# The setup stage of a two-layer kernel, reordered: filter rows before context rows, spectra among the context tiles, biases added by a matmul

## What was changed

The row products of the filter follow the hidden layer directly, and the context tiles come behind them. Six of the twelve spectra run between context tiles, the other six after. `Wp2` is loaded before the context and split on GpSimd; VectorE takes over the hidden layer's high halves. The two long bias vectors are loaded on 128 partitions, rounded in the upper 64 and replaced by the remainder in the lower 64, and added to each product by one more matmul against a constant 1/64. ScalarE evicts filter rows with the window as its scale; the context's layer norm is centre times gain, then rstd and shift, both on VectorE, from PSUM. W2a and W1b parts are loaded one behind each context store; W1a and the first two parts of W1b at the end. The bias rows become columns by one-row matmuls with the identity. The wait for the swapped spectra moves from the start of the first stage to the piece that reads them.

```diff
...
         g1c, be1c, b1c = (sb(n, [P, KC if n != "b1c" else NF]) for n in ("g1c", "be1c", "b1c"))
+        mean = sb("mean_of_rows", [2 * HALF, P], F32R)
+        brow = sb("bias_rows", [2 * HALF, 2, D])
+        brow_split = sb("bias_rows_split", [2 * HALF, 2, D], F32R)
...
+        row_ps = bps + ps
...
-        HID = [(f, m) for f in range(KH) for m in range(L // 512)]
+        HID = [(f, m) for m in range(L // 512) for f in range(KH)]
...
             sp.dma_start(a_col[:, :], bcast(T["a"])).then_inc(s_in, 16)
+            m_wp2.load(sp)
+            for n, v in enumerate(("bp2", "b_in")):
+                sp.dma_start(brow[:, n, :], bcast(T[v], 2 * HALF)).then_inc(s_brl, 16)
             m_win.load(sp)
             m_ct.load(sp)
-            for n in vec:
-                sp.dma_start(vec[n][:, :], bcast(T[n])).then_inc(s_vec, 16)
-            m_wp2.load(sp)
-            sp.dma_start(bp2[:, :], bcast(T["bp2"])).then_inc(s_bp2, 16)
             m_dft.load(sp)
...
             m_inv.load(sp)
+            for n in vec:
+                sp.dma_start(vec[n][:, :], bcast(T[n])).then_inc(s_vec, 16)
...
+            for m in range(LT):
+                store_windowed(sp, m)
+            sp.wait_ge(s_pad, 32)
+            for n in range(RB):
+                sp.wait_ge(s_st[n], 16 * (LT // RB))
+            def load_piece(n):
+                ph, p = PC[n]
+                if n >= RG:
+                    sp.wait_ge(s_spec, n - RG + 1)
+                r = 2 * EDGES[p] + 2 - ph
+                sp.dma_start(gin[:, n % RG, :], gpad[r:r + 2 * P - 1:2, :]).then_inc(s_gin[n % RG], 16)
+            def store_z(n):
                 sp.wait_ge(s_zlo, n + 1)
                 r = rows[n]
                 sp.dma_start(zhi[n * P:n * P + r, :], zh[0:r, n % RZ, :].bitcast(F32)).then_inc(s_zst[n % RZ], 16)
                 sp.dma_start(zlo[n * P:n * P + r, :], zl[0:r, n % RZ, :].bitcast(F32)).then_inc(s_zst[n % RZ], 16)
+            for n in range(RG):
+                load_piece(n)
+            sp.wait_ge(s_flo, 1)
+            for ph, r in enumerate(ZPH):
+                sp.dma_start(fz[r:2 * r, ph, :].bitcast(F32), fz_lo[0:r, ph, :]).then_inc(s_fz, 16)
+                sp.dma_start(fz[2 * r:3 * r, ph, :].bitcast(F32), fz[0:r, ph, :].bitcast(F32)).then_inc(s_fz, 16)
+            for n in range(ZT - 3):
+                store_z(n)
+                if n < KC:
+                    sp.dma_start(w2a[n], T["W2a"][n * P:(n + 1) * P, :]).then_inc(s_w2a[n], 16)
+                else:
+                    m_w2.load(sp, (n - 2,) if n < 6 else ())
+            for n in range(RG, RG + 4):
+                load_piece(n)
+            store_z(ZT - 3)
             sp.wait_ge(s_mm, ZT)
...
+            m_w1.load(sp, (0,))
+            for n in range(RG + 4, 2 * NP):
+                load_piece(n)
+            store_z(ZT - 2)
+            m_w1.load(sp, (1,))
+            store_z(ZT - 1)
+            m_w2.load(sp, (0, 1))
+            for q in range(NP // 2):
+                swap(sp, q)
             for n in range(RZ):
                 sp.wait_ge(s_zst[n], 32 * len(range(n, ZT, RZ)))
...
+            for k in range(KH):
+                m_wp2.split_lo(pool, k, on=nc.gpsimd)
+            ln0.pool(pool, 0)
+            for n in range(ZT):
                 r, k = rows[n], n % 2
                 pool.wait_ge(s_mv, n + 1)
                 nc.gpsimd.tensor_scalar(veps[0:r, k:k + 1], mv[0:r, k, 1:2], 1.0, EPS, ALU.mult, ALU.add)\
...
                 pool.wait_ge(s_veps, n + 1)
                 nc.gpsimd.tensor_tensor(rstd[0:r, k:k + 1], veps[0:r, k:k + 1], const[0:r, 0, 0:1], ALU.pow)\
                   .then_inc(s_rstd, 1)
...
+            def context_hi(k):
+                m_win.split_hi(act, k)
+                m_ct.split_hi(act, k)
+            def windowed(m):
+                act.wait_ge(s_row, m + 1)
+                if m >= RB:
+                    act.wait_ge(s_st[m % RB], 16 * (m // RB))
+                nc.scalar.activation(wh[:, m % RB, :], row_ps[m % RP][:, :], ACT.Copy, scale=win_l[:, m:m + 1])\
+                  .then_inc(s_wh, 1)
...
-                act.wait_ge(s_gb, 2 * n + 2)
+                act.wait_ge(s_n, n + 1)
...
+            for n in range(NH - 2):
                 hidden(n)
...
+                if n < KH:
+                    m_wp2.split_hi(act, n)
+            act.wait_ge(s_brl, 32)
+            nc.scalar.activation(brow_split[:, :, :], brow[:, :, :], ACT.Copy).then_inc(s_brh, 1)
+            act.wait_ge(s_win, 1)
+            context_hi(0)
+            hidden(NH - 2)
+            windowed(0)
+            context_hi(1)
+            hidden(NH - 1)
+            windowed(1)
+            context_hi(2)
+            windowed(2)
+            context_hi(3)
+            windowed(3)
+            windowed(4)
             m_dft.split_hi(act, 0)
             act.wait_ge(s_fraw, 32)
             nc.scalar.activation(fz[0:ZPH[0], :, :], fz_lo[:, :, :], ACT.Copy).then_inc(s_fhi, 1)
+            windowed(5)
             m_inv.split_hi(act, 0)
+            windowed(6)
+            windowed(7)
+            act.wait_ge(s_cols, 48)
             for n in range(ZT):
                 z_hi(n)
...
+                if 2 <= n < 2 + RG // 2:
+                    piece_hi(2 * n - 4)
+                    piece_hi(2 * n - 3)
+                if n >= 7:
+                    g1_copy(2 * n - 14)
+                    g1_copy(2 * n - 13)
+            for n in range(RG):
+                piece_hi(RG + n)
+            for f in range(4, NF):
+                m_w2.split_hi(act, f)
+            for n in range(0, RG, 2):
+                g1_copy(RG + n)
+                g1_copy(RG + n + 1)
+                if n < KC:
+                    m_w1.split_hi(act, n)
+                    m_w1.split_hi(act, n + 1)
+            for f in range(4):
+                m_w2.split_hi(act, f)
...
         @block.vector
         def _(dve):
             nc.vector.memset(zero[:, :], 0.0).then_inc(s_zero, 1)
+            nc.vector.memset(mean[:, :].bitcast(F32), 1.0 / HALF).then_inc(s_mean, 1)
             m_wp1.split_lo(dve, 0)
             m_pet.split_lo(dve, 0)
             dve.wait_ge(s_ea, 1)
             nc.vector.tensor_scalar(arg[:, :], negl[:, :], ea[:, 0:1], None, ALU.mult).then_inc(s_arg, 1)
...
+            def hidden_split(n):
                 f, m = HID[n]
+                dve.wait_ge(s_silu, n + 1)
+                nc.vector.tensor_copy(hp[0][:, f, m * 512:(m + 1) * 512], ps[n % R][:, :]).then_inc(s_hhi, 1)
                 dve.wait_ge(s_hhi, n + 1)
                 nc.vector.tensor_tensor(hp[1][:, f, m * 512:(m + 1) * 512], ps[n % R][:, :],
                                         hp[0][:, f, m * 512:(m + 1) * 512].bitcast(F32),
                                         ALU.subtract).then_inc(s_hlo, 1)
+            def context_lo(k):
+                m_win.split_lo(dve, k)
+                m_ct.split_lo(dve, k)
             def z_stats(n):
                 r, k = rows[n], n % 2
                 dve.wait_ge(s_mm, n + 1)
...
+                if n >= 2:
+                    dve.wait_ge(s_n, n - 1)
+                nc.vector.bn_stats(stats[0:r, k, :], zps[k][0:r, :]).then_inc(s_zstat, 1)
                 dve.wait_ge(s_zstat, n + 1)
                 nc.vector.bn_aggr(mv[0:r, k, :], stats[0:r, k, :]).then_inc(s_mv, 1)
...
+            def z_centre(n):
                 r, k = rows[n], n % 2
                 if n >= RZ:
                     dve.wait_ge(s_zst[n % RZ], 32 * (n // RZ))
+                dve.wait_ge(s_mv, n + 1)
+                nc.vector.scalar_tensor_tensor(z1[0:r, n % RZ, :], zps[k][0:r, :], mv[0:r, k, 0:1], vec["g_ln"][0:r, :],
+                                               ALU.subtract, ALU.mult).then_inc(s_zc, 1)
+            def z_affine(n):
+                r, k = rows[n], n % 2
+                dve.wait_ge(s_zc, n + 1)
                 dve.wait_ge(s_rstd, n + 1)
...
+                at = z1[0:r, n % RZ, :]
+                nc.vector.scalar_tensor_tensor(at, at, rstd[0:r, k:k + 1], vec["beta_ln"][0:r, :],
+                                               ALU.mult, ALU.add).then_inc(s_n, 1)
             def z_lo(n):
                 r = rows[n]
...
                 nc.vector.tensor_tensor(zl[0:r, n % RZ, :], z1[0:r, n % RZ, :], zh[0:r, n % RZ, :].bitcast(F32),
                                         ALU.subtract).then_inc(s_zlo, 1)
...
+            def piece_lo(n):
                 dve.wait_ge(s_ghi, n + 1)
                 nc.vector.tensor_tensor(gl[:, n % RG, :], gin[:, n % RG, :], gh[:, n % RG, :].bitcast(F32),
                                         ALU.subtract).then_inc(s_glo, 1)
...
+            for n in range(NH - 2):
+                hidden_split(n)
+            dve.wait_ge(s_brh, 1)
+            low = slice(HALF, 2 * HALF)
+            nc.vector.tensor_tensor(brow_split[low, :, :], brow[low, :, :], brow_split[low, :, :].bitcast(F32),
+                                    ALU.subtract).then_inc(s_brs, 1)
+            context_lo(0)
```

(207 more changed lines are left out.)

112 lines of the change are left out of this document (14 added, 98 removed).

## What the kernel has to compute

```python
z = z @ W_in + b_in                                   # z: context, 16 x 77 rows of 512
zn = _layernorm(z, g_ln, beta_ln)
fz = jnp.fft.rfft(zn, n=2 * L, axis=1)                # L = 1024
h = jax.nn.silu(pe @ Wp1 + bp1) @ Wp2 + bp2           # 1024 x 128 -> 640 -> 512
window = jnp.exp(-jnp.arange(L, dtype=jnp.float32) * jnp.exp(a[0]))
wfh = jnp.fft.rfft(window[:, None] * h, n=2 * L, axis=0)
cwhz = jnp.fft.irfft(wfh[None] * fz, n=2 * L, axis=1)[:, :L]
dcwhz = cwhz[:, idx]                                  # every second row
xr = _ffn(x, g1, be1, W1a, b1a, W1b, b1b)             # layernorm, 512 -> 1024 -> 512, residual
y = _ffn(xr * dcwhz, g2, be2, W2a, b2a, W2b, b2b)
```

## Where the time went without the edit

| | before |
|---|---|
| median of 3 runs | 2466.68 us (2465.21 to 2468.33) |
| the profiled execution's own time | 2466.03 us |
| its span | 2464.3 us |
| TensorE busy | 2385.8 us (97% of the span) |
| VectorE busy | 1486.5 us (60%) |
| ScalarE busy | 951.2 us (39%) |
| GpSimd busy | 541.7 us (22%) |
| first product of the first feed-forward stage starts at | 147.27 us |

### Its profile

The page is one execution under the profiler, slowest core; times in us unless marked ns, Lnnn a source line. Parts: engine busy times, 40 slices in busy tenths (PEclk is TensorE's granted clock), DMA queues, the critical chain, the costliest instruction groups (busy, mean ns, idle before and its releaser), DMA issues.

```text
span 2464.3 us, 30854 instructions
## 1 busy us (share of the span) xinstructions
PE 2385.8 (97%) x10706; PEld 1953.7 (79%) x10706; DVE 1486.5 (60%) x2671; ACT 951.2 (39%) x1540; POOL 541.7 (22%) x588
## 2 busy tenths in 40 slices
PE   6889999999999999999999999999999999999997
PEld 4568888888888888788888888888788888888886
DVE  6568899998999998566666666665531221122121
ACT  4344444444444444343333433333442222222221
POOL 3312111121211120233433443442110110110011
PEclk9989999999999999999999999999999999999999
DMA  4731112111121112322222222222320110111011
GB/s 175 242 85 43 43 57 67 44 42 42 42 70 55 42 42 103 136 103 86 86 102 85 87 101 85 94 94 95 115 52 1 34 34 6 28 34 26 8 17 18
DMA packets 88129, 167.55 MB, mean 68 GB/s; under 512 B 13796, under 2 KB 14284, under 8 KB 88070
## 3 DMA queue, kind: packets, MB, share of 16 engines
q1 hardware_dynamic: 78342, 141.55, 16.7%
q0 software_dynamic: 9728, 25.24, 4.5%
HBM read 97.18 MB, written 66.28 MB: 66 GB/s over the span
## 4 chain that ended last, share of the span: by engine, by line
PE 85%; DVE 3%; ACT 3%; issue 2%; DMA 0%; SPq 0%; POOL 0%; ACTq 0%; POOLq 0%; DVEq 0%
PE ffn_acc L771 40%; PE ffn_up L220 39%; PE ffn_side L220 4%; PE ffn_side L779 2%; DVE a_ta L1099 1%; DVE a_tb L1095 1%; ACT a_zs L980 1%; ACT tokens L973 1%; DVE ffn_xTl L820 0%; ACT ffn_xTh L801 0%; ACT ffn_up L789 0%; PE ffn_side L1350 0%; DMA a_zn<-zlo 0%; ACT ffn_hidh L795 0%; ACT spectra L191 0%
## 5 line engine op out<-in xcount | busy, mean ns | idle before, releaser
L771 PE MATMUL ffn_acc<-weights,ffn_hidh 128*128 128x512 f32 x2560 | 878.0, 392 | 1.0 <-DVE weights L197 1.0
L806 DVE TENSOR_TENSOR ffn_hidl<-ffn_up,ffn_hidh 128x512 fp32r<-128x512 f32 x384 | 263.3, 686 | 712.7 <-ACT ffn_hidh L795 712.7
L771 PEld LDWEIGHTS ffn_acc<-weights,ffn_hidh 128*128 128x128 f32 x2560 | 480.9, 188 | 99.3 <-DVE weights L197 1.4
L220 PE MATMUL ffn_up<-ffn_xTh,spectra 128*128 128x512 f32 x1536 | 518.5, 392 | 7.6 <-DVE ffn_hidl L806 4.7
L220 PE MATMUL ffn_up<-ffn_xTh,weights 128*128 128x512 f32 x1536 | 517.6, 391 | 0.0
L795 ACT ACTIVATE ffn_hidh<-ffn_up 128x512 fp32r<-128x512 f32 x384 | 229.6, 598 | 620.2 <-PE ffn_acc L771 617.7
L220 PE MATMUL ffn_up<-ffn_xTl,spectra 128*128 128x512 f32 x1024 | 399.7, 390 | 0.0
L771 PE MATMUL ffn_acc<-weights,ffn_hidl 128*128 128x512 f32 x1024 | 398.9, 390 | 0.0
L220 PEld LDWEIGHTS ffn_up<-ffn_xTh,spectra 128*128 128x128 f32 x1536 | 288.4, 189 | 68.0 <-DVE ffn_hidl L806 5.1
L220 PEld LDWEIGHTS ffn_up<-ffn_xTh,weights 128*128 128x128 f32 x1536 | 290.1, 189 | 61.8
L1099 DVE TENSOR_TENSOR a_ta<-a_ta,a_tb 128x512 f32<-128x512 f32 x288 | 229.1, 796 | 2.2
(11 more groups left out here) (139 smaller groups left out, 2664.9 us busy)
## 6 DMA issues: line engine op xcount, KB each, us to landing
y_mid<-tokens SPq DMA_DIRECT2D x32, 512.0 KB, 3.0
tokens<-y_mid SPq DMA_DIRECT2D x16, 1024.0 KB, 7.7
b_x<-in_x SPq DMA_DIRECT2D x16, 1024.0 KB, 5.5
out<-rk_u SPq DMA_DIRECT2D x16, 1024.0 KB, 4.2
tokens<-in_x SPq DMA_DIRECT2D x30, 512.0 KB, 7.2
tokens<-rows_by_rank SPq DMA_DIRECT2D x16, 512.0 KB, 4.3
weights_raw<-in_W SPq DMA_DIRECT2D x4, 1024.0 KB, 12.7
weights_raw<-in_W SPq DMA_DIRECT2D x8, 512.0 KB, 6.8
```

The source lines that it names most:

```text
L220: last = pe.matmul(out, a, b, start=(n == 0), stop=(n == len(pairs) - 1))
L771: last = pe.matmul(self.acc[t][:, :], a, b, start=(f == 0 and n == 0), stop=(f == self.nf - 1 and n == 2), skip_group_check=True)
L806: self.nc.vector.tensor_tensor(self.hid[1][:, f % 2, :], self.up[f % 2][:, :], self.hid[0][:, f % 2, :].bitcast(F32), ALU.subtract)\
```

## Expected

Serial setup until 146.28 us was the only part affected, TensorE running nearly without gaps afterwards. Setup would end near 121 instead of 136 us, the first stage's start be perhaps 1 to 2 shorter: 15 to 18 less, 2450 us, range 2441 to 2460.

## Timing with the edit

Run time went down by 0.77%.

| | after | before, beside it |
|---|---|---|
| median | 2447.29 us of 4 runs (2447.04 to 2447.53) | 2465.94 us of 4 runs (2464.91 to 2468.33) |
| ratio | 0.9923, 95% interval 0.9911 to 0.9935 | |
| the profiled execution's own time, its span | 2447.48 us, 2445.7 us | 2466.03 us, 2464.3 us |

The kernel is 18.65 us faster. The first stage's context products, which started at 146.28 us, start at 127.01 us, 19.27 us earlier. From there to the end it takes 2445.7 - 127.01 = 2318.7 us, before 2464.3 - 146.28 = 2318.0. So all of the gain was made in setup; the rest of the kernel took 0.7 us longer than before.

The account below looks back on a forecast made before the run.

Parts of the forecast that it names:

- The hidden layer and the rows: Setup: hidden layer and split of Wp2 until about 25 us, then filter rows with bias, 128 passes, 29 us, to 55.
- GpSimd's two passes and VectorE as the pace before: Context before: ten tiles took about 38 us; GpSimd's two passes of some 1.4 us per tile and VectorE share the pace.
- 13 matmuls a tile: Context before: 13 passes a tile at the filter rows' rate would take 30 us, against about 38 us taken.
- VectorE's four long passes of 0.69 us and a short one: Context after: VectorE's passes take about 3.2 us per tile, near TensorE's 3.0.
- six pieces and six spectra inside: Context after: the ten tiles with these inside take about 39 us, to 94.
- The tail: Setup behind the context: W2a's bias products 8 us, six spectra 4, W1a's 8, columns, splits and barrier 7; ends near 121.
- The danger named: Tail behind late W1a and half of W1b loads stretches from 27 to 45 us, context tile 4.2 on VectorE: 2476 us.
- The start of the first stage: After setup: stays some 10 us long, perhaps 1 to 2 shorter because the swaps no longer hold it.

## Review

### Why the prediction was right

The forecast was 2450 us, 15 to 18 us less, all of it in setup; 2447.29 us was measured, 18.65 us less than the kernel before. Hidden layer and rows shrank, the context took in six spectra at its old length and the tail shrank, all as forecast; two of the sums agree better than their terms do, as said below.

**Main cause.** Two parts of the change make the gain, each worth about half of it as long as all spectra stand behind the context tiles. With the new arithmetic of the context tile alone (bias by a matmul, gain and shift on VectorE instead of GpSimd), in the old order, the kernel took 9.3 us less (ratio 0.9958, interval 0.9942 to 0.9975). With the rest of the change and the old arithmetic, and all spectra behind the context tiles, it took 8.7 us less (0.9963, 0.9948 to 0.9978). With both, spectra still behind, it took 20.6 us less (0.9917, 0.9899 to 0.9934), about the sum of 18.0. The second part holds the order, the loads, Wp2's split on GpSimd and the evictions of the filter rows together; which of these earns the 8.7 us was not taken apart by a run. The trace of that run says where the gain stands: from 9.90 us, hidden layer and rows took 42.3 us in place of 49.7, and TensorE's wait inside the hidden layer, 7.88 us before, while VectorE split the context's operands, was 0.33. In the change as made, with six spectra among the tiles, the shares do not add up: there the second part without the new arithmetic gained nothing (2467.1 us, ratio 1.0004).

**The hidden layer and the rows.** The forecast let the filter rows start at about 25 us and end at 55. They started at 19.94 and ended, with the last two hidden tiles among them, at 51.99: the five GpSimd splits of Wp2 (1.28 us each) ran beside the hidden layer, and TensorE's wait for VectorE inside it, 7.9 us before for the context's splits, was 1.0. This term was 3 us too long, which is about what the forecast was off by.

**The context tile.** The forecast named GpSimd's two passes and VectorE as the pace before. With the old arithmetic and all spectra behind, this shows: a tile took 3.88 us, of which GpSimd's four instructions fill 3.67 (0.25, 0.55, 1.59 and 1.28), and VectorE's normalising pass lasted 1.31 us beside them, where it took 0.51 alone. The forecast set this pace against 13 matmuls a tile; the kernel before has 12, so the room was larger than it said. For after it took VectorE's four long passes of 0.69 us and a short one, some 3.2 us, against TensorE's 3.0. By these numbers the short pass would take 0.4 us; it took 0.18, while two of the long ones took 0.75, and VectorE needed 0.70 + 0.18 + 0.75 + 0.68 + 0.75 = 3.06 us. With the spectra behind, TensorE took 29.65 us for ten tiles. That both engines are this close is why each pass counts: with the bias alone put back on VectorE, a tile took 3.67 us there and the kernel 6.1 us longer.

With six pieces and six spectra inside, 39 us were forecast and 38.9 measured. How ten tiles of 3.2 us become 39 was not worked out, so that the agreement within 0.1 us is luck. The 38.9 are 29.65 for ten tiles, 4.1 for the 18 matmuls of six spectra at 0.227 us, two waits of 0.86 and 1.86, and 2.4 more, of which 1.8 stand from 84.75 to 90.88 us, behind the longer wait, where 19 matmuls took 6.13 us at a granted clock of 0.72.

**The six spectra among the tiles.** The forecast counted them as work that costs its own time there, and this holds: behind the tiles, with their pieces loaded ahead of the second half of W1a and of W1b's first two parts, the kernel took 2445.27 us, which the intervals do not tell from the change as made. What matters about the spectra is what their pieces queue behind. With the pieces' loads behind all of W1a and half of W1b, TensorE waited 8.0 us in one place and the kernel took 2452.11 us. With the old arithmetic and the spectra among the tiles, a chain over GpSimd, ScalarE and VectorE made tiles of 8.12 us, and the whole gain was gone (2467.1 us, ratio 1.0004).

**The tail.** Forecast: 8 us of W2a's bias products, 4 of spectra, 8 of W1a's, 7 of columns, splits and barrier, 27 in all. Measured: 7.0, 6.7, 7.0 and 6.4, and 27.0 from 90.88 to the barrier at 117.90. The spectra were mis-sized, since VectorE does W1b's splits between the pieces, and the bias products were cheaper; that the total agrees is luck, because these misses cancel. The danger named, a tail of 45 us by late loads of the weights and waits in series, with 4.2 us of VectorE's time per context tile, did not come. Late loads of another kind, those of the pieces, cost 8.0 us when they were issued last.

**The start of the first stage.** 10.2 us before, 1 to 2 less forecast, 9.1 measured. The reason given, that the wait for the swapped spectra moved, was not tested by a run of its own.

**What stood off the prediction, and fell.** The first theory after the result was known, that the order carries nearly all of the gain, did not hold: in the old order too, the new arithmetic shortened the context from 38.5 to 32.8 us.

### What to carry to other kernels

When two engines come within some per cent of each other on a tile, count every pass on both: a pass of 0.69 us on VectorE that a matmul of 0.23 us replaces was worth 6 us over ten tiles. Look at what a piece of side work stands behind, both on the engine and in the load queue, before looking at whether it fits into a gap: issuing the pieces ahead of two groups of weight loads was worth 6.8 us here, while no gain from the place of the spectra themselves was shown. And measure the parts of a change in both surroundings, because one run here, the old arithmetic with the spectra among the tiles, would have credited the arithmetic with all of it.

### What the runs showed of the hardware that was not expected

TensorE's granted clock was higher where its waits were shorter. Before, it was 0.82 in the hidden layer, 0.91 in the context and 0.90 from the bias products to the barrier, where TensorE's longest waits between products were 7.88, 2.85 and 2.96 us (the last just ahead of the first bias product); after, it was 1.00, 0.96 and 0.97, and the longest waits 0.36, 1.86 and 1.06 us (1.00 is the level of 2.4 GHz; 0.50, that of 1.2 GHz, stood in both kernels in the 9 to 10 us before the first stage's products). W1a's bias products, 16 instructions in the trace, took 8.37 us before and 7.03 us after.

VectorE's normalising pass, from one SBUF tile with two scalars, took, in the kernel before, 0.51 to 0.53 us where neither gain nor shift ran on GpSimd beside it and 1.33 to 1.66 us where GpSimd's shift was running. The Trainium skill, on the page "SBUF — State Buffer", section "Who interferes with whom", says that such a pass in VectorE's two-port mode and a GpSimd instruction exclude each other and the later one waits; the trace agrees, with those numbers. Each of the four long passes ends 0.28 to 0.29 us behind the GpSimd pass beside it; their starts lie within 0.25 us, too close to tell which was the later.

Turning a bias row into columns by plain fp32 matmuls of the row with one element of the identity, 16 instructions in the trace, took 1.94 us on TensorE, with no trip through memory.
